# Keys and values in one projection, context kept in PSUM, and a gate broadcast over 512 tokens, in a four-layer image kernel

## What was changed

The k and v projections become one product of 512 columns; the maximum of k is subtracted by a row that is zero over v. v gets a column of ones, so that one product per half gives the context and the sum of k. The context is summed over an image's 32 tiles in PSUM, opened and closed by a product with a zero row, where before VectorE added every tile to a buffer; it now comes with its axes exchanged, so two transposes and a copy stand in front of the product with w_out. The three scalar projections of layer 3 each go through a weight that is broadcast over the columns; x1 is taken back to one value per partition by a multiplication with the identity and a reduction. The gates of 512 tokens are computed together, put on a diagonal, broadcast by one product with ones and applied channel-major in two VectorE operations of 1024 columns. The output is stored channel-major, 512 KB at a time, and the host transposes it; before, TensorE transposed both operands and four stores of 128 KB were made.

```diff
             def att_b(pi, s, q, par, i):
-                m = (pi * CHUNKS + s) * QT + q
-                sp.wait_ge(S["a_out"], m + 2)
-                sp.dma_start(out[at(pi, 1), at(s * CHUNK + q * P), :].rearrange("b p c -> p (b c)"), outt)\
-                    .then_inc(S["outst"], 16)
-                sp.wait_ge(S["outst"], (m + 1) * 16)
-                sp.sem_inc(S["out_free"], 1)
+                if q < QT - 1:
+                    return
+                c = pi * CHUNKS + s
+                sp.wait_ge(S["a_out"], c + 2)
+                hold(sp)
+                sp.dma_start(halves(out, pi, s * CHUNK, CHUNK), xp[:, par, :, :]).then_inc(S["outst"], 16)
+                sp.wait_ge(S["outst"], (c + 1) * 16)
+                sp.sem_inc(S["xp_rel"], 1)
...
                 act.activation(ke, psP[:, 1, 0:C], ACT.Exp)
-                act.activation(vv, psP[:, 1, C:2 * C], ACT.Copy).then_inc(S["q_ev"], 1)
+                act.activation(vv[:, :, 0:P], psP[:, 1, C:2 * C].rearrange("p (h n) -> p h n", h=CH), ACT.Copy)\
+                    .then_inc(S["q_ev"], 1)
...
-                affine(lambda h: gt[:, h, :], lambda h: xp[:, par, h, q * P:(q + 1) * P], "P")\
-                    .then_inc(S["a_gt"], 1)
+                    act.wait_ge(S["a_out"], pi * CHUNKS + s + 1)
+                    affine(lambda h: gn[:, h, :], lambda h: xp[:, par, h, :], "P").then_inc(S["a_gn"], 1)
                 act.wait_ge(S["x_own"], (pi + 1) * X_STEPS)
                 for j in range(4):
                     act.wait_ge(S["a_ttr"], m * 4 + j + 1)
                     hold(act)
                     act.activation(ex[:, j % 2, :], x02[:, 0, j * 1024:(j + 1) * 1024], ACT.Exp,
                                    bias=nb[:, 2, at(s * QT + q, 1)], scale=x1c[:, at(s * QT + q, 1)],
-                                   accum_out=dn[:, 0, j:j + 1]).then_inc(S["a_x"], 1)
-
-            def att_b(pi, s, q, par, i):
-                m = (pi * CHUNKS + s) * QT + q
-                act.wait_ge(S["a_tr"], m + 1)
-                act.activation(xs, psP[:, 1, 0:C], ACT.Copy).then_inc(S["a_xs"], 1)
-                act.wait_ge(S["a_feat"], m + 1)
-                act.activation(gex[:, :], feat[:, :], ACT.Exp, scale=-1.0).then_inc(S["a_gex"], 1)
+                                   accum_out=dn[:, q, 0, j:j + 1]).then_inc(S["a_x"], 1)
+                if q == QT - 1:
+                    act.wait_ge(S["a_feat"], pi * CHUNKS + s + 1)
+                    act.activation(gex[:, :], feat[:, :], ACT.Exp, scale=-1.0).then_inc(S["a_gex"], 1)
+
+            def ctx_end(pi):
+                act.wait_ge(S["m_tr"], pi + 1)
+                act.activation(cmT, psO[:, 0, 0:C].rearrange("p (h n) -> p h n", h=CH), ACT.Copy)\
+                    .then_inc(S["m_ev"], 1)
...
+                mm(psM[:, 0:CH * (P + 1)], kmrow[0:1, C:C + P], cst[0:1, 0:CH * (P + 1)], True, False)
...
-                over_h(psP[:, 1, 0:C], lambda h: gt[:, h, :], lambda h: w_qkv[:, h, C:2 * C], more=True)
-                mm(psP[:, 1, 0:C], ones_m[0:1, :], kmrow[0:1, :], False, True)
-                over_h(psP[:, 1, C:2 * C], lambda h: gt[:, h, :], lambda h: w_qkv[:, h, 2 * C:3 * C])
+                over_h(psP[:, 1, :], lambda h: gt[:, h, :], lambda h: w_qkv[:, h, C:3 * C], more=True)
+                mm(psP[:, 1, :], ones_m[0:1, :], kmrow[0:1, :], False, True)
...
-                pe.wait_ge(S["q_acc"], m + 1)
                 for h in range(CH):
-                    a, k = h * (P + 1), slice(h * P, (h + 1) * P)
-                    mm(psM[:, a:a + P], vv[:, k], ke[:, k])
-                    ins = mm(psM[:, a + P:a + P + 1], ke[:, k], ones_m[:, 0:1])
+                    ins = mm(psM[:, h * (P + 1):(h + 1) * (P + 1)], ke[:, h * P:(h + 1) * P], vv[:, h, :], False, False)
                 ins.then_inc(S["q_ctx"], 1)
                 if q + 1 < QT:
                     project(pi, s, q + 1)
-                pe.wait_ge(S["q_n"], m + 1)
+                pe.wait_ge(S["q_n"], m + 2)
                 pe.wait_ge(S["q_T"], m + 1)
                 for h in range(CH):
                     ins = pe.transpose(psO[:, 0, h * P:(h + 1) * P], qn[:, h * P:(h + 1) * P], ident)
                 ins.then_inc(S["q_tr"], 1)
 
             def ctx_end(pi):
-                pe.wait_ge(S["m_own"], pi * 2 + 2)
+                mm(psM[:, 0:CH * (P + 1)], kmrow[0:1, C:C + P], cst[0:1, 0:CH * (P + 1)], False, True)\
+                    .then_inc(S["m_ctx"], 1)
+                pe.wait_ge(S["m_own"], pi * 3 + 3)
+                pe.wait_ge(S["q_T"], (pi + 1) * TILES + 1)
                 for h in range(CH):
-                    ins = mm(psM[:, h * C:(h + 1) * C], cm[:, h, :], w_o2[:, h, :])
+                    ins = pe.transpose(psO[:, 0, h * P:(h + 1) * P], cm[:, h, :], ident)
+                ins.then_inc(S["m_tr"], 1)
+                pe.wait_ge(S["m_ev"], pi + 1)
+                for h in range(CH):
+                    ins = mm(psM[:, h * C:(h + 1) * C], cmT[:, h, :], w_o2[:, h, :])
                 ins.then_inc(S["m_mm"], 1)
 
             def out_a(pi, c, slot, hc):
                 pe.wait_ge(S["l_gn"], k + 1)
                 pe.wait_ge(S["l_ev"], k + 1)
                 pe.wait_ge(S["l_red"], k + 1)
-                for a in range(2):
-                    over_h(psP[:, a, :], lambda h: w13[:, a, h, :], lambda h: gn[:, h, :])
-                for q in range(QT):
-                    ins = over_h(psM[:, q:q + 1], lambda h: gn[:, h, q * P:(q + 1) * P], lambda h: w3[:, 1, h:h + 1])
+                for a, dst in enumerate((psP[:, 0, :], psO[:, 0, :], psP[:, 1, :])):
+                    ins = over_h(dst, lambda h: wb[:, a, h, :], lambda h: gn[:, h, :])
                 ins.then_inc(S["l_mm"], 1)
 
             def att_a(pi, s, q, par, i):
-                m = (pi * CHUNKS + s) * QT + q
-                pe.wait_ge(S["a_gt"], m + 1)
-                pe.wait_ge(S["a_out"], m + 1)
-                for h in range(CH):
-                    k = slice(h * P, (h + 1) * P)
-                    pe.transpose(psP[:, 0, k], gt[:, h, :], ident)
-                    ins = pe.transpose(psP[:, 1, k], xp[:, par, h, q * P:(q + 1) * P], ident)
-                ins.then_inc(S["a_tr"], 1)
                 if q == QT - 1:
-                    pe.wait_ge(S["a_tr"], m + 1)
-                    pe.sem_inc(S["xp_rel"], 1)
+                    c = pi * CHUNKS + s
+                    pe.wait_ge(S["a_dg"], c + 1)
+                    pe.wait_ge(S["a_out"], c + 1)
+                    mm(psP[:, 0, :], ones_m, dg4.rearrange("p q n -> p (q n)")).then_inc(S["a_bc"], 1)
...
-                dve.wait_ge(S["q_ctx"], m + 2)
-                dve.tensor_tensor(ctxa[:, :, :], psM[:, 0:CH * (P + 1)].rearrange("p (h n) -> p h n", h=CH),
-                                  ctxa[:, :, :], ALU.add).then_inc(S["q_acc"], 1)
-                dve.wait_ge(S["q_acc"], m + 2)
...
-                    dve.tensor_tensor(cm[:, h, :], ctxa[:, h, 0:P], const("heads"), ALU.mult)
-                dve.reciprocal(rden[:, :], ctxa[:, :, P]).then_inc(S["m_own"], 2)
+                    dve.tensor_tensor(cm[:, h, :], ctxs[:, h, 0:P], const("heads"), ALU.mult).then_inc(S["m_own"], 1)
+                dve.reciprocal(rden[:, :], ctxs[:, :, P]).then_inc(S["m_own"], 1)
...
-                dve.tensor_scalar(x1c[:, at(c * QT, QT)], psM[:, 0:QT], b3[:, 1:2], None, ALU.add)\
-                    .then_inc(S["l_red"], 1)
+                dve.scalar_tensor_tensor(dg4, psO[:, 0, :].rearrange("p (q n) -> p q n", q=QT), b3[:, 1:2],
+                                         ident.unsqueeze(1).broadcast_to([P, QT, P]), ALU.add, ALU.mult)\
+                    .then_inc(S["l_own"], 1)
+                dve.wait_ge(S["l_own"], k + 1)
+                hold(dve)
+                dve.tensor_reduce(x1c[:, at(c * QT, QT)], dg4, AX.X, ALU.add).then_inc(S["l_red"], 1)
...
-                                             1.0, 0.0, ALU.mult, ALU.add, dn[:, 1, j:j + 1]).then_inc(S["a_ttr"], 1)
+                                             1.0, 0.0, ALU.mult, ALU.add, dn[:, q, 1, j:j + 1]).then_inc(S["a_ttr"], 1)
+                if q < QT - 1:
+                    return
+                c = pi * CHUNKS + s
+                w = Steps(c, A_STEPS)
                 dve.wait_ge(S["a_ttr"], m * 4 + 6)
-                dve.tensor_reduce(dn2[:, :], dn[:, :, :], AX.X, ALU.add).then_inc(S["a_own"], 1)
+                dve.tensor_reduce(dn2[:, :, :], dn[:, :, :, :], AX.X, ALU.add).then_inc(S["a_own"], 1)
                 dve.wait_ge(S["a_own"], w.next())
-                dve.reciprocal(rec[:, :], dn2[:, 0:1]).then_inc(S["a_own"], 1)
+                dve.reciprocal(rec[:, :], dn2[:, :, 0]).then_inc(S["a_own"], 1)
                 dve.wait_ge(S["a_own"], w.next())
-                dve.tensor_tensor(feat[:, :], dn2[:, 1:2], rec[:, :], ALU.mult).then_inc(S["a_feat"], 1)
-
-            def att_b(pi, s, q, par, i):
-                m = (pi * CHUNKS + s) * QT + q
-                w = Steps(m, A_STEPS)
```

(84 more changed lines are left out.)

2 lines of the change are left out of this document (removed).

## What the kernel has to compute

```python
# layer 0: deformable sampling: per token 8 groups x 9 points, bilinear gather; then @ w_out
# layer 1: nearest of 1024 codes
# layer 2: linear attention, 8 heads of 32
q, k, v = split(x @ w_qkv)                 # x: normalised, (4096 tokens, 256)
q = softmax(q, channels of the head) * 32**-0.5
k = softmax(k, tokens)
context = einsum('bhdn,bhen->bhde', k, v)
out = einsum('bhde,bhdn->bhen', context, q) @ w_out
# layer 3: gate
x0, x1, x2 = x @ w1 + b1, x @ w2 + b2, x @ w3 + b3     # one scalar per token
sm = softmax(x0[:, :, None] * x1[:, None, :], axis=1)
x = x + sigmoid(einsum('bn,bnm->bm', x2, sm)) * norm(x)
```

## Baseline

| | before |
|---|---|
| time, median of 3 | 26643.33 us (26637.62 to 26647.94) |
| span of the profiled execution | 34082.8 us |
| GpSimd busy | 18741.4 us, 55% |
| VectorE busy | 13727.5 us, 40% |
| TensorE busy | 8767.5 us, 26% |
| ScalarE busy | 3824.8 us, 11% |
| DMA | 1875.06 MB, 55 GB/s over the span |

### Profiler output for the unedited kernel

The page is one execution under the profiler, slowest core; times in us unless marked ns, Lnnn a source line. Parts: engine busy times, 40 slices in busy tenths (PEclk is TensorE's granted clock), DMA queues, the critical chain, the costliest instruction groups (busy, mean ns, idle before and its releaser), DMA issues.

```text
span 34082.8 us, 144403 instructions
## 1 busy us (share of the span) xinstructions
PE 8767.5 (26%) x30664; PEld 6047.8 (18%) x30664; DVE 13727.5 (40%) x18638; ACT 3824.8 (11%) x7806; POOL 18741.4 (55%) x18436
## 2 busy tenths in 40 slices
PE   2011222312222222231222312223122221222225
PEld 1011111211112111121111211112111211111113
DVE  3324333354423544235432354323543335442454
ACT  1000000021000210002100021000210002100123
POOL 5756645555455554556555565455555556555650
PEclk6555565655656556565555655556555565565566
DMA  2211111211112111121111211112111121111211
GB/s 71 61 55 57 53 48 55 63 55 56 48 56 63 56 54 48 56 61 57 53 52 54 62 56 53 52 54 63 56 53 55 50 64 57 50 48 46 61 52 37
DMA packets 1065007, 1875.06 MB, mean 55 GB/s; under 512 B 328689, under 2 KB 567537, under 8 KB 1064562
## 3 DMA queue, kind: packets, MB, share of 16 engines
q0 software_dynamic: 589824, 1209.14, 12.8%
q1 hardware_dynamic: 474738, 661.42, 5.9%
HBM read 1564.11 MB, written 305.14 MB: 55 GB/s over the span
## 4 chain that ended last, share of the span: by engine, by line
issue 40%; another core or an unknown queue 27%; DVE 15%; PE 6%; POOL 5%; ACT 3%; SPq 2%; DVEq 1%; DMA 0%; ACTq 0%; POOLq 0%
POOL gath L657 5%; DVE samp L1450 4%; DVE gath L1443 3%; PE psF L885 3%; PE psP L885 2%; DVE R L1335 2%; PE psM L885 1%; ACT R L700 1%; DVE wx L1265 1%; ACT wx L805 1%; SPq L274 1%; DVEq L1335 0%; DVEq L1334 0%; DVE R L1315 0%
## 5 line engine op out<-in xcount | busy, mean ns | idle before, releaser
L657 POOL DMA_INDIRECT gath<-table,idx x18432 | 18741.2, 1017 | 14203.0 <-DVE idx L1407 8397.2
L1450 DVE TENSOR_REDUCE samp<-gath 128x128 f32<-128x4608 f32 x512 | 4066.7, 7943 | 3.2
L1443 DVE TENSOR_TENSOR gath<-gath,wts 128x4608 f32<-128x4608 f32 x512 | 2534.3, 4950 | 1560.6 <-DMA gath<-table,idx 1495.6
L1472 DVE SCALAR_TENSOR_TENSOR x1t<-psS,cols,xr 128x128 f32<-128x128 f32 x512 | 155.8, 346 | 5647.1 <-remote 4478.1
L885 PE MATMUL psF<-w_in,stg 128*128 128x256 f32 x4352 | 1343.6, 477 | 1599.5 <-issue 832.5
L885 PE MATMUL psP<-wx,R 128*128 128x256 f32 x3072 | 1259.1, 569 | 1235.1 <-issue 892.0
L805 ACT ACTIVATE wx<-big,nb,x1c 128x1024 f32<-128x1024 f32 x1024 | 1260.1, 1232 | 2535.8 <-DVE dn L1265 1837.1
L1265 DVE CUSTOM_DVE_ANT_0 wx<-wx,big 128x1024 f32<-128x1024 f32 x1024 | 1241.8, 1224 | 549.3 <-issue 277.4
L885 PEld LDWEIGHTS psF<-w_in,stg 128*128 128x128 f32 x4352 | 1045.8, 246 | 1881.0 <-issue 1307.0
L1194 DVE TENSOR_REDUCE qmx<-psP 128x8 f32<-128x256 f32 x256 | 108.7, 425 | 3097.6 <-remote 2218.6
L885 PE MATMUL psM<-big 128*128 128x128 f32 x8192 | 1219.5, 320 | 438.1 <-DVE big L1157 394.6
(11 more groups left out here) (173 smaller groups left out, 14128.8 us busy)
## 6 DMA issues: line engine op xcount, KB each, us to landing
gath<-table,idx POOLq DMA_INDIRECT x18432
xp<-x SPq DMA_DIRECT2D x384, 512.0 KB
table<-R SPq DMA_DIRECT2D x238, 512.0 KB
x<-xp SPq DMA_DIRECT2D x128, 512.0 KB
R<-in_xT SPq DMA_DIRECT2D x112, 512.0 KB
xr<-in_xT SPq DMA_DIRECT2D x256, 128.0 KB
x<-x1t SPq DMA_DIRECT2D x256, 128.0 KB
out<-R SPq DMA_DIRECT2D x256, 128.0 KB
```

What stands on the lines that cost most here:

```text
L657: pool.indirect_dma_start(gath[:, slot, k, :], None, table[:, :], bass.IndirectOffsetOnAxis(ap=idx[:, slot, k:k + 1].bitcast(U32), axis=0))\
L1443: dve.tensor_tensor(quads, quads, wts[:, slot, k, :].rearrange("p k a -> p (k a)").unsqueeze(2) .broadcast_to([P, HK * 4, GC]), ALU.mult). ...
L1450: return dve.tensor_reduce(samp[:, j * P:(j + 1) * P].rearrange("p (g c) -> p g c", g=G // 2), gath[:, slot, j * HK:(j + 1) * HK, :].rearr ...
L1472: ins = dve.scalar_tensor_tensor(x1t[:, h, :], psS[:, 1, h, :], cols[:, 3, h:h + 1], xr[:, h, :], ALU.add, ALU.add)
```

## On the chip

Change in run time: +0.54%.

The kernel after takes 26784.9 us (median of 4, 26767.94 to 26797.77), the kernel before 26643.37 us; the ratio is 1.0054, 95% interval 1.0042 to 1.0067. The change makes the kernel 141 us slower, half a per cent.

What follows compares the result with a forecast made beforehand. The prediction took the sampling layer's gathers, waiting mostly for indices from VectorE, to set the frame. Its terms, -140, -47, +67, +20 and -14 us, summed to -114 us: 26530 us, range 26270 to 26720.

Steps and rivals of the forecast that it cites:

- The step that failed first: Sampling layer: GpSimd's idle time before a gather was put down mostly to indices that VectorE computes, so VectorE's order between them counts.
- -140: Beside the gate stage: small gate operations of three of four groups leave VectorE, 2.5 us less a tile, 56 tiles.
- -47: Beside q, k and v: VectorE loses four additions of 0.42 us a tile; half of 94 us in 56 tiles counted.
- +67: Scalar projections: two more operations of 512 columns, less a small one, 1.2 us for each of 56 chunks.
- +20 us: After the context: the transposes and the copy cost about 3 us an image.
- TensorE's work there stays about even: q, k and v: TensorE's work was expected about even, since the maximum's row doubles in width.
- The last image's gate stage, -14 us expected: Last image, nothing beside it: 30.4 instead of 32.2 us for 512 tokens, eight times.
- The named way to a slower time: Gate's end around the tail, ScalarE unable to run ahead: VectorE loses 4 us a tile, about 26890 us; slower 0.17.

## Review

### Why the prediction was wrong

The prediction was 26530 us, 114 us faster; measured were 26784.9 us, 141 us slower.

**The main cause of the measured outcome.** GpSimd issues the 18432 gathers one behind the other, and they alone set the pace of the sampled part: from first to last they take 25283.4 us before and 25404.6 us after. A gather waits for nothing that VectorE computes, but it is held by VectorE instructions that read two operands from SBUF, and the change adds 120.2 us of such holding: 64.0 us under the multiply-and-sums of the gate stage, 47.6 us under the new residual addition with both operands in SBUF, 23.8 us under the sampling multiplication, less 15.2 us elsewhere (each gather put down to the instruction that it overlapped longest). Together with 30 us behind the gathers, where the last image runs alone, this makes the 152.8 us between the two profiled executions; the medians are 141 us apart. With the gated product written to PSUM, so that the addition reads one operand from SBUF, the addition's part went, the stretch of the gathers was 33.4 us shorter and the kernel took 26750.99 us, 34 us less. With the layer 2 part of the change alone the stretch of the gathers was unchanged (25282.3 us). The idle time between the gathers is 5617 us in both kernels, so nothing points to the changed stores, which were not run alone.

**The step that failed first: what the gathers wait for.** The prediction read from the profile of before that GpSimd is idle for indices from VectorE, 8397 us, and counted every microsecond in VectorE's order. That profile's span was 34082.8 us against 26643 us timed. Profiled again at 26643.1 us, the same kernel shows no wait for an index in 18432 gathers, with never more than 0.317 us between two, and every sum on VectorE's order beside the sampling, -140, -47, +67 and +20 us, was worth nothing as such. The text beside the profile of before says itself that this execution was 7439 us longer than the timed ones and that gaps beside the gathers need not carry over; the prediction then built on such a gap.

**Beside the gate stage, -140 us expected,** for small gate operations that leave VectorE's order. Measured there: 15 us more in the image looked at (797 and 812 us), and seven images have such a stage. Two reasons. The new addition of 1.22 us takes the place of operations with at most one operand in SBUF. And the multiply-and-sums, whose number and length are the same, hold gathers for 200.8 us instead of 136.8 us, since they start at another moment. With the small gate operations (0.8 us) between the multiplication and them, the gather that the multiplication had let go was followed by one that took 1.61 us; without them it took 1.97 us, and with an operation of 0.69 us put back it took 1.43 us. That operation gave the kernel back 30 us of the gathers' time whether its operand came from PSUM or from SBUF (25374.2 and 25375.4 us), so the moment counts and not the kind of instruction in between. The moments follow one relation in the traces. A gather under way when such an instruction starts is not lengthened; the next one is, and it ends 0.81 to 0.83 us after the end of the instruction. In the kernel after this holds for all 510 gathers held by a sampling multiplication and all 55 held by a residual addition. As free gathers start every 1.25 us and take 0.94 us, the next gather is lengthened by (start of the instruction, counted from the start of the gather under way) + (its length) - 1.37 us where that is positive. For the residual addition (1.22 us) started 1.10 us after a gather this gives 0.95 us, and 0.95 us were measured; for the multiplications it comes out to within 0.02 us in 476 of the 477 cases that start less than 1.20 us after a gather. Of the 33 that start later, 27 leave the next gather free and hold the one behind it. An instruction of 1.22 us cost 0 to 1.04 us, by its place alone. This relation was read from the traces and not tried by shifting one instruction in steps. The operation put back recovered 42 of the 64 us under the multiply-and-sums; where the other 22 us come from, and the multiplication's own 23.8 us, stays open.

**Layer 2, -47 us expected for additions that VectorE loses and +20 us for the end of the context.** With that part alone the kernel took 26665.96 us, 22 us more than before, all of it in the last image. Half of it, 11 us, is the stage of q, k and v, and the doubled row of the maximum accounts for that. The prediction said that TensorE's work there stays about even, and so put nothing in the sum. The busy time did stay even (228 and 231 us), but a group of 128 tokens took 6.58 us instead of 6.16 us at 2.4 GHz; with the row over k alone it took 6.15 us. The whole stage then took 238.6 us, against 290.1 us in the kernel after and 278.9 us in the one before; at most 27 of the 51 us are the row's own, and the rest goes with a better granted clock (0.83 instead of 0.68), whose cause is open.

**The last image's gate stage, -14 us expected.** This held: 263.2 us before and 251.7 us after, to the kernel's end, -11.5 us; 31.37 us for 512 tokens, where 30.4 were expected: 5.57 us for 128 tokens, with 5.6 expected, and 9.1 us for the end, with 8 expected. What was left out is what the rest of that image loses: q, k and v 11 us, scalar projections 11 us, 7 us in the stage of the codes, whose code is the same, and 12.5 us between the stages. For the scalar projections the prediction had the size about right, 1.2 us for 512 tokens against 1.34 us measured, but counted it (+67 us) only beside the gathers, where it is worth nothing. The 7 us came with the layer 2 part alone too; their cause is open.

**The named way to a slower time** (VectorE loses 4 us a tile in its order, 26890 us) did not come: VectorE's order is not the limit, and the time was slower by another way.

### What to carry to other kernels

Where indirect DMAs issued by GpSimd set the pace, as they did here, VectorE's busy time counts for nothing as long as no gather waits for its results, and what counts is the operands of its instructions. Each one that reads two operands from SBUF can hold a gather, and the longer it is the more: one of 0.46 us up to 0.17 us here, one of 1.22 us up to 1.04 us, one of 4.95 us up to 4.8 us. So put one of the operands in PSUM where that is possible. Taking small operations away can cost time, because it moves the long ones to other moments. And compare a profile's span with the timed runs before reading any gap in it.

### What the runs showed of the hardware

- An indirect DMA of 128 rows of 512 bytes takes GpSimd 0.944 us where nothing holds it, and the next starts 0.30 us later. Of 25283.4 us from first to last gather in the kernel before, 2276 us are excess over that, and 2020 us of those lie under 510 multiplications of 4.95 us, 3.96 us each. The Trainium skill, page "SBUF — State Buffer", section "Who interferes with whom", takes `tensor_tensor` to spare descriptor generation, since that needs the write interface, and calls this inferred; here a `tensor_tensor` with two SBUF inputs holds an indirect DMA almost for its whole length. The measurement decides.
- 510 reductions of 7.9 us with one SBUF input, and 55 additions of 1.22 us with one operand in PSUM, held the gathers by less than 0.5 us in all.
- A matmul over one row of contraction costs by its columns: its two instructions took 2.07 us for 512 columns and 1.22 us for 256, at 1.2 GHz. Four over 128 rows and 512 columns took 3.75 us there. With the needless half of the row left away the stage's granted clock was 0.83 instead of 0.68, in one run.
